# GpSimd drains after every indexed DMA of a two-layer attention and mixture kernel

## What was changed

Each of the four helpers that begin an indexed DMA on GpSimd gets one more instruction behind the DMA, a drain of GpSimd. Nothing else differs: the order of the DMAs, their semaphores and their waits stay.

```diff
@@ scatter(i)
                 pool.indirect_dma_start(xs, bass.IndirectOffsetOnAxis(ap=slot[:, t, k:k + 1], axis=0),
                                         xn2all[:, t, :].bitcast(I32), None).then_inc(s_scat[g // HGROUPS], 16)
+                pool.drain()
```

## What the kernel has to compute

```
x = x + tanh(g_xattn[0]) * attention0(layernorm(x), ctx)   # 16 heads, rope, band of 32
x = x + tanh(g_ffn[0])   * mixture0(layernorm(x))          # 64 experts of width 88, 8 per token, and a shared one
x = x + tanh(g_xattn[1]) * attention1(layernorm(x), ctx)   # 16 heads, full
x = x + tanh(g_ffn[1])   * mixture1(layernorm(x))          # 8 experts of width 512, 2 per token, gelu
```

## Where the time went without the edit

| | before |
|---|---|
| median of 3 runs | 1688.14 us (1672.9 to 1689.29) |
| profiled execution | 1683.93 us, span 1682.1 us |
| busy, TensorE | 1145.5 us (68%) |
| busy, VectorE | 756.2 us (45%) |
| busy, ScalarE | 612.6 us (36%) |
| busy, GpSimd | 689.7 us (41%) |
| indexed DMAs of GpSimd | 256 scatters and 256 gathers, then 64 scatters and 80 ways back |

### One profiled run, no edit

One profiled execution on the slowest core, in us unless ns is written; L12 is line 12 of the kernel. 1 busy time (PEld: TensorE's weight loads), 2 busy tenths in 40 slices (PEclk: granted clock), 3 DMA queues, 4 the chain that ended last, 5 costly groups with the idle time before them and its releaser, 6 DMA issues.

```text
span 1682.1 us, 28174 instructions
## 1 busy us (share of the span) xinstructions
PE 1145.5 (68%) x8822; PEld 956.9 (57%) x8822; DVE 756.2 (45%) x2773; ACT 612.6 (36%) x1505; POOL 689.7 (41%) x767
## 2 busy tenths in 40 slices
PE   5867777676101756999297667277687887668993
PEld 3654555455101555999196556155566665568993
DVE  4655544454000543886154334154556563333353
ACT  3634433333000122555043233153344443434552
POOL 1034334346774410000614444554554544544442
PEclk9978867667555877999588787565766666678997
DMA  6424012201111134665254444222221110212243
GB/s 170 95 76 110 30 40 84 77 29 40 53 52 34 57 113 137 176 170 168 70 145 136 116 121 118 81 79 70 57 68 42 48 42 30 64 45 70 74 135 102
DMA packets 228049, 144.02 MB, mean 86 GB/s; under 512 B 55058, under 2 KB 213186, under 8 KB 227906
## 3 DMA queue, kind: packets, MB, share of 16 engines
q1 hardware_dynamic: 151618, 65.37, 14.6%
q0 software_dynamic: 20992, 43.30, 8.5%
q10 hardware_dynamic: 55296, 33.56, 7.0%
HBM read 78.76 MB, written 64.49 MB: 85 GB/s over the span
## 4 chain that ended last, share of the span: by engine, by line
PE 48%; issue 16%; another core or an unknown queue 15%; DVE 8%; ACT 5%; SPq 4%; DMA 2%; POOL 0%; DVEq 0%; POOLq 0%; ACTq 0%
PE bank L830 5%; PE bank L639 5%; PE bank L626 4%; PE bank L604 4%; PE bank L905 4%; PE bank L856 4%; PE bank L915 4%; PE bank L676 3%; PE bank L807 2%; PE bank L615 2%; PE bank L655 2%; PE bank L841 2%; SPq L487 2%; PE bank L610 2%
## 5 line engine op out<-in xcount | busy, mean ns | idle before, releaser
L1794 POOL DMA_INDIRECT expert_rows<-xn2T,slot x256 | 247.0, 965 | 116.5 <-issue 81.3
L1813 POOL DMA_INDIRECT xn2T<-expert_results,slot x128 | 123.1, 962 | 270.8 <-DMA expert_results<-arena 195.7
L1835 POOL TENSOR_SCALAR ve<-mv 128x2 f32<-128x2 f32 (+2 forms) x53 | 12.0, 227 | 431.2 <-DVE mv L1268 269.9
L830 PE MATMUL bank<-wexp,arena 128*128 x768 | 150.0, 342 | 53.3 <-ACT arena L1087 25.4
L1579 DVE TENSOR_TENSOR arena<-arena,bank 128x176 f32<-128x176 f32 x224 | 71.1, 334 | 206.0 <-ACT arena L1092 112.8
L830 PEld LDWEIGHTS bank<-wexp,arena 128*128 128x128 f32 x768 | 124.9, 204 | 59.8 <-issue 58.5
L856 PE MATMUL bank<-wexp,arena 88*128 x768 | 113.7, 296 | 46.2 <-issue 43.7
L1226 DVE TENSOR_REDUCE nmax<-bank 128x8 fp32r<-128x512 f32 x128 | 85.2, 674 | 122.2 <-PE bank L610 71.4
L1092 ACT ACTIVATE arena<-bank 128x176 f32<-128x176 f32 x224 | 69.5, 317 | 187.9 <-remote 84.6
L986 ACT ACTIVATE work<-bank 128x512 f32<-128x512 f32 x128 | 76.6, 598 | 167.0 <-PE bank L626 113.9
L856 PEld LDWEIGHTS bank<-wexp,arena 88*128 88x128 f32 x768 | 103.7, 210 | 50.2 <-issue 50.0
(11 more groups left out here) (211 smaller groups left out, 2388.5 us busy)
## 6 DMA issues: line engine op xcount, KB each, us to landing
arena<-expert_rows SPq DMA_DIRECT2D x384, 64.0 KB
expert_results<-arena ACTq DMA_DIRECT2D x96, 256.0 KB
expert_rows<-zero SPq DMA_DIRECT2D x130, 64.0 KB
arena<-in_ctxT ACTq DMA_DIRECT2D x32, 256.0 KB
xg<-expert_rows SPq DMA_DIRECT2D x80, 68.0 KB
expert_rows<-xn2T,slot POOLq DMA_INDIRECT x320
wx<-in_mix SPq DMA_DIRECT2D x16, 256.0 KB
late_rows<-expert_results SPq DMA_DIRECT2D x8, 512.0 KB
```

Source lines behind the costliest of these rows:

```text
L830: mm = pe.matmul(out[:, b * 2 * I0:(b + 1) * 2 * I0], xgT[:, n % 2, 2 * h + b, :], wflat[:, bass.ds(offsets[m][2 * h + b], 2 * I0)], start ...
L1794: pool.indirect_dma_start(xs, bass.IndirectOffsetOnAxis(ap=slot[:, t, k:k + 1], axis=0), xn2all[:, t, :].bitcast(I32), None).then_inc(s_sc ...
L1813: pool.indirect_dma_start(rows[:, k, :].bitcast(I32), None, ys, bass.IndirectOffsetOnAxis(ap=slot[:, t, k:k + 1], axis=0)).then_inc(ready, 16)
```

## Expected

GpSimd's unbroken runs of indexed transfers were taken to govern the other engines, though GpSimd is not the busiest. 1688 less 190 us of holds plus 45 us of drain time gave 1543, taken as 1540 us, range 1400 to 1710.

## On the chip

Run time went up by 38.2%.

| | before | after |
|---|---|---|
| median | 1688.71 us (10 runs, 1672.9 to 1697.62) | 2330.01 us (10 runs, 2319.83 to 2343.98) |
| ratio | 1 | 1.3824, 95% interval 1.3773 to 1.3875 |
| span of the profiled execution | 1682.1 us | 2327.2 us |
| busy, TensorE | 1145.5 us (68%) | 1096.1 us (47%) |
| busy, GpSimd | 689.7 us (41%) | 693.0 us (30%) |

A forecast was written before the change was run, and what follows sets the result against it.

The forecast's parts named there:

- the price of a drain: On GpSimd's 592 indexed transfers: a drain as long as the present gap, 0.3 us, 178 us together, 45 coming back.
- the slack: GpSimd, idle about 59% of the span, absorbs most of 178 us; last scatters and second-half gathers are near the path.
- the holds: Hand-overs between engines held up during unbroken GpSimd transfer runs; ending them gives back 85, 20, 30, 25 and 30 us.
- The other side: Backlog behind GpSimd untouched by drains; runs everything waits behind grow up to a quarter, near 1740 us; slower chance 0.21.

## Review

### Why the prediction was wrong

The prediction was 1540 us, faster with a chance of 0.66; the kernel takes 2330.01 us, 38% more than 1688.71 us.

**The main cause.** A drain after an indexed DMA keeps GpSimd from the next one for 1.76 us more (gap 0.30 us before, 2.06 us after), so its step goes from 1.26 to 3.02 us, and 656 such steps make GpSimd, which was busy for 41% of the time, the bound of the kernel. By the two traces GpSimd's gaps around transfers grew by 1273 us; 631 us of that were taken from its waits for the other engines, and the remaining 642 us are the loss, with 645.1 us between the spans. With one drain after every eighth transfer in place of one after each, GpSimd's gaps grew by 128 us only and the kernel took 1503.09 us: the number of drains is the loss.

**The step that failed: the price of a drain.** The prediction said that no row gives it and took 0.3 us, the gap that was there already: 178 us of GpSimd's time for 592 transfers, of which 45 us were to come back as loss. It is 1.76 us in quiet stretches and (1201.6 + 71.4) / 656 = 1.94 us on average, some six times the price, and there are 656 transfers, as the table of the kernel before adds up (256, 256, 64 and 80). The loss that the prediction took for 45 us is that of 1273 us of GpSimd's time.

**The step that followed from it: the slack.** The prediction put most of the drains' time in slack. Over the whole span that was fair for 178 us, but not in the long runs of transfers, of which it said that GpSimd is not the busiest engine there. Between 431 and 527 us GpSimd is busy 72.8 us of 96 and TensorE 10.4, and with its gaps of 0.30 us GpSimd has no slack in that stretch at all. GpSimd waited 773.8 us for other engines before; 1273 us do not fit into that. The end of the first scatters moved from 599 to 932 us, the end of the gathers from 1362 to 1848 us, and between 800 and 900 us TensorE, VectorE and ScalarE did no work at all. It would have been enough to ask how long one transfer takes to land: 2.2 us in the trace after. At the end of the kernel before, SyncE went on 2.3 us after the last way back was begun (1662.61 to 1664.91 us), so a landing of at most 2.3 us could be read before. With a drain priced at a landing, 656 steps of 2.2 us and 0.3 us make 1640 us for GpSimd, nearly the whole kernel, before any of its waits and small operations, and the forecast would have turned over.

These are the rows of before that show it:

```profile
1662.61 0.96 POOL L1830 DMA_INDIRECT expert_results<-yb,back  x1 [0.30 <-issue]
1664.91 2.02 SPq L505 DMA_DIRECT2D late_rows<-expert_results  x4
```

The Trainium skill, in "DMA: Bandwidth & Descriptors", section "Anatomy of one DMA — SWDGE (gpsimd) path", gives such a DMA a fixed cost of about 2.0 us, most of it the receipt of the write; with its rate, 64 KB come to an estimate of 2.15 us, and the trace here agrees with 2.2 us.

**What was right: the holds and what they are worth.** The prediction said that hand-overs between the other engines are held up while GpSimd begins transfers one after another, that a drain ends this, and that this is worth 190 us. It ends it: waits of VectorE and ScalarE for which the trace knows no releaser, 719 us in 143 waits before, are not there in the trace after, and "another core or an unknown queue" went from 15% of the chain to nothing. SyncE began to load the experts' rows at 527 us instead of 568, though each step of GpSimd was more than twice as long. But this gain lies on other engines, which then stand waiting for GpSimd. With a drain after every eighth transfer, where the price is a tenth, the kernel took 178 us less than the kernel before on the same chip (1503.09 beside 1680.67). That this is near 190 us does not confirm the sum: 481 us of such waits were still there, only shorter (at most 9.1 us, before 38.2).

**The other side, as it was told.** The prediction's way to a slower kernel had the backlog behind GpSimd untouched by drains, each step a quarter longer, and 1740 us. The direction was right and the mechanism was not: the holds went, and the time was lost all the same.

**What the drain waits for.** It waits for the landing of the transfer, and the gap grows with it. Four single transfers of the kernel after:

| begun at, us | landed after, us | next one begun after, us |
|---|---|---|
| 850.01 | 2.2 | 3.00 |
| 639.72 | 2.8 | 3.59 |
| 635.82 | 3.1 | 3.90 |
| 630.11 | 4.9 | 5.71 |

The next transfer begins 0.8 us after the landing each time. Of these 0.8 us the drain itself takes 0.07: in the trace after, the records of the drains end 0.07 to 0.08 us after the transfer has landed, in all 655 places where another instruction follows. What then comes decides the rest. An indexed DMA begins 0.72 us after the drain's end, a small operation of GpSimd 0.11 us after it (medians of 610 and 45). These are a transfer, a small operation behind its drain, and the drains of the scatters (shortest, median and longest, in ns):

```profile
109.22 0.96 POOL L1794 DMA_INDIRECT expert_rows<-xn2T,slot  x1 [2.06 <-issue]
111.65 0.22 POOL L1839 TENSOR_SCALAR ve<-mv 128x2 f32<-128x2 f32 x1 [1.47 <-issue]
...
L1796 POOLq DRAIN  x256: 2496/2524/5922, 94.5 to 931.3; - x128
```

With a wait for the landing in place of the drain the next transfer began 0.3 us after the landing (step 2.50 us), and the kernel took 2026.55 us. With that wait and then the drain the drain took 0.11 us, the step was 3.09 us and the kernel took 2375.13 us. With two drains in a row it took 2375.21 us, 0.07 us for each added drain. So a drain is over almost as soon as the transfer has landed, and its surplus of 0.5 us over the wait lies in the indexed DMA that begins late behind it. Why it does is open.

**What holds the other engines** is also open. It is not that transfers follow one another without another instruction: with a small write of GpSimd between them the kernel took 1695.92 us beside 1680.67, and holds of up to 27.8 us stayed. It is not a pile of transfers: with at most two scatters of the first mixture in flight VectorE was still held for 21.7 us in the long run, and the kernel took 1624.68 us (ratio 0.977). What ended the holds altogether is GpSimd waiting out each transfer before it begins the next, with a drain or with a plain wait for the landing: in neither of these traces is one left. A drain after every eighth transfer made them shorter, 481 us in place of 719. Whether it counts that two transfers overlap or that GpSimd stands still in between, no run separates.

### What to carry to other kernels

A drain or a wait after a DMA has to be priced at the landing of that DMA, not at an instruction: multiply it by the number of DMAs and compare with the issuing engine's idle time before anything else. Where many indexed DMAs of GpSimd in a row hold up the other engines, one drain after every few of them is worth a trial: here one after every eighth gave a good part of the relief at a tenth of the price, 1503 us beside 1681, where one after each gave 2330 beside 1689. No other spacing was measured. An engine that is idle 59% of the time can become the bound when a step that it takes 656 times more than doubles.

### What the runs showed of the hardware

- An indexed DMA of 128 rows of 512 bytes occupies GpSimd for 0.96 us. As a scatter of the first mixture it lands 2.2 us after it was begun in the median, and after 5.6 us at the latest (kernel after). Without a wait GpSimd begins the next after 1.26 us, before the first has landed.
- A drain behind such a DMA is over 0.07 us after the landing. The next indexed DMA begins 0.72 us after that (gap 2.06 us), a small operation 0.11 us. Behind another drain a drain costs 0.07 us. Behind a row of transfers begun some 1.3 us apart the gap was 2.40 us, hardly more than behind one.
- A wait for the landing's semaphore in place of the drain lets the next indexed DMA begin 0.27 us after the landing (gap 1.53 us).
- While GpSimd begins such DMAs every 1.26 us without waiting, hand-overs between the other engines are held up, by up to 38.2 us in the kernel before. For 11 us after a long run (527 to 538 us) TensorE, VectorE and ScalarE did nothing, and hardly any data moved (DMA share 0.02). With each transfer waited out, no such hold is in the traces.
- The granted clock of TensorE in that long run was 0.51, near its 1.2 GHz level, with TensorE busy 10.4 of 96 us; with a drain every eighth transfer it was 0.73 in the same stretch with 60.9 us busy.
